# Two-layer recurrent and attention network with experts: attention weights and means moved into PSUM banks, orders beside the experts changed, fourteen tiles beside the scatter

**Profiler page.** One profiled execution on the slowest core, in us unless ns is written; L12 is line 12 of the kernel. 1 busy time (PEld: TensorE's weight loads), 2 busy tenths in 40 slices (PEclk: granted clock), 3 DMA queues, 4 the chain that ended last, 5 costly groups with the idle time before them and its releaser, 6 DMA issues.

```text
span 1104.9 us, 21652 instructions
## 1 busy us (share of the span) xinstructions
PE 905.9 (82%) x6507; PEld 787.5 (71%) x6508; DVE 792.5 (72%) x1524; ACT 495.5 (45%) x1439; POOL 567.8 (51%) x397
## 2 busy tenths in 40 slices
PE   0759999799999999954854888699998999988951
PEld 0335555499999999953833777588888888888840
DVE  6737777556666666649758999577777887777865
ACT  1326666443434343424611222355655656655622
POOL 0164555112222222233203888477787788887785
PEclk9889999899999999985556999799999999999975
DMA  9999000001111111124002111345545455545246
GB/s 255 233 222 134 26 26 29 15 26 37 36 36 33 36 31 32 36 67 98 1 0 79 38 43 39 77 116 139 135 132 147 130 139 150 142 128 147 77 116 189
DMA packets 117992, 98.67 MB, mean 89 GB/s; under 512 B 12121, under 2 KB 111333, under 8 KB 117920
## 3 DMA queue, kind: packets, MB, share of 16 engines
q1 hardware_dynamic: 108608, 80.84, 30.9%
q0 software_dynamic: 9312, 16.94, 4.9%
HBM read 65.76 MB, written 34.26 MB: 91 GB/s over the span
## 4 chain that ended last, share of the span: by engine, by line
PE 54%; POOL 11%; issue 11%; DVE 9%; DMA 7%; ACT 3%; SPq 3%; POOLq 0%; DVEq 0%; ACTq 0%
PE bank L1337 12%; PE bank L1348 11%; POOL xs L552 7%; PE bank L1458 5%; PE bank L1291 4%; PE bank L1292 4%; DMA gs<-work 3%; PE bank L1271 3%; DMA xs<-work 2%; PE bank L1398 2%; PE bank L1390 2%; DVE bank L1048 2%; POOL gs L557 2%; PE bank L1384 2%; SPq L420 2%
## 5 line engine op out<-in xcount | busy, mean ns | idle before, releaser
L534 POOL TENSOR_TENSOR work<-work 128x2048 f32<-128x2048 f32 x48 | 195.6, 4075 | 62.4 <-ACT work L724 42.5
L517 POOL DMA_INDIRECT gs<-work x72 | 71.1, 987 | 200.6 <-DVE work L971 196.4
L1458 PEld LDWEIGHTS bank<-ident,work 128*128 128x128 f32 x1024 | 117.7, 144 | 54.3 <-issue 37.1
L1458 PE MATMUL bank<-ident,work 128*128 128x128 f32 x1024 | 126.5, 278 | 29.8 <-DVE work L1080 21.4
L1041 DVE TENSOR_TENSOR work<-bank,work 128x2048 f32<-128x2048 f32 x64 | 146.0, 2282 | 0.2 <-ACT work L730 0.2
L1337 PE MATMUL bank<-work 128*128 128x128 f32 x1152 | 142.1, 277 | 0.0
L1348 PE MATMUL bank<-wts,work 128*128 x1152 | 140.2, 275 | 0.0
L1337 PEld LDWEIGHTS bank<-work 128*128 128x128 f32 x1152 | 136.3, 194 | 0.0
L1348 PEld LDWEIGHTS bank<-wts,work 128*128 128x128 f32 x1152 | 134.2, 192 | 0.0
L552 POOL DMA_INDIRECT xs<-wts,pos_i x64 | 82.9, 1295 | 37.7 <-issue 19.2
L557 POOL DMA_INDIRECT gs<-work x91 | 90.8, 998 | 21.0 <-issue 18.8
(11 more groups left out here) (216 smaller groups left out, 1864.4 us busy)
## 6 DMA issues: line engine op xcount, KB each, us to landing
work<-in_wl SPq DMA_DIRECT2D x182, 193.5 KB, 2.6
wts<-gs SPq DMA_DIRECT2D x16, 512.0 KB, 7.0
xs<-work SPq DMA_DIRECT2D x13, 458.5 KB, 13.7
work<-xs SPq DMA_DIRECT2D x91, 65.5 KB, 2.5
xs<-work SPq DMA_DIRECT2D x8, 580.5 KB, 12.7
work<-xs SPq DMA_DIRECT2D x72, 64.5 KB, 1.8
x_all<-in_x SPq DMA_DIRECT2D x8, 512.0 KB, 7.3
out<-x_all SPq DMA_DIRECT2D x16, 256.0 KB, 2.3
```

What stands on the lines that cost most here:

```text
L534: nc.gpsimd.tensor_tensor(av[g % 2].rearrange("p (g h d) -> p g h d", g=H, h=H), a_b, v_b, ALU.mult).then_inc(b_avp.sem, 1)
L1458: last = mm(banks[heads_bank(i)][:, t * P:(t + 1) * P], av[n % 2][:, g * P:(g + 1) * P], ident[:, :], is_transpose=True, start=(g == 0), s ...
```

**Starting point.**

| what | value |
|---|---|
| median of the runs | 1107.83 us |
| the profiled execution's own time | 1106.7 us |
| span of its trace | 1104.9 us |
| mean granted TensorE clock | 0.914 |
| busy PE, DVE, ACT, POOL | 905.9, 792.5, 495.5, 567.8 us |
| L552, GpSimd's scatters of the normalised rows | 64, mean 1295 ns |
| L1048, VectorE's scores (sum over a head's features) | 36, mean 2284 ns |
| L1041, VectorE's products | 64, mean 2282 ns |
| L534, GpSimd's weighing of the values | 48, mean 4075 ns |

**Computes.**

```python
xn = _layernorm(x)
# attention over the 16 heads of each token (8 features per head)
qkv = einsum('bnm,fm->bnf', xn, Wqkv).reshape(b, n, 16, 24)
q, k, v = split(qkv)
attn = softmax(einsum('bnhd,bngd->bnhg', q, k) / 8)
s = einsum('bnhg,bngd->bnhd', attn, v).reshape(b, n, 128) @ Wproj.T + bproj
# two of eight experts per token, three layers each
cw = top-2 of softmax(xn @ gate_w.T + gate_b), held against columns 0 and 1
for e in range(8):
    h = relu(xn @ w1[e] + b1[e]); h = relu(h @ w2[e] + b2[e]); h = h @ w3[e] + b3[e]
    out = out + cw[..., e:e+1] * h
x = x + s * silu(out)
```

**Modification.**

- `G1` goes from 16 to 14, so fourteen tiles run beside the scatter and fifty with the experts.
- The exponentials of tiles below G1 are written to PSUM banks 4 and 5 and read there by VectorE, for the denominators and for weighing the values; the parts of all these tiles go through bank 3, the heads' sums of all blocks through bank 7. TensorE waits for the last two of these weighings before it uses banks 4 and 5 for the experts.
- The means of layer 1's normalisation are written to and read from bank 7.
- With the experts, TensorE puts the heads' sum behind the first expert step in every fourth tile, and the parts behind it too, and transposes the parts back behind the second; ScalarE's order follows.
- GpSimd issues the expert scatters that have become ready before a tile's weighing and not behind the one before, and what is left at the end.

```diff
-G1 = 16
+G1 = 14
...
-    def heads_bank(i):
-        return 5 if i == 1 else 7
...
+        def weights_of(g):
+
+            return banks[4 + g % 2][:, 0:H * H] if g < G1 else A[g % 2]
...
 # GpSimd
-                a_b = A[g % 2].rearrange("p (h g) -> p g h", h=H).unsqueeze(3).to_broadcast([P, H, H, HD])
+                a_b = weights_of(g).rearrange("p (h g) -> p g h", h=H).unsqueeze(3).to_broadcast([P, H, H, HD])
...
-                weigh_v(g)
-                while sent <= min(steps(g)[-1] - 2 if steps(g) else NT2 - 1, NT2 - 1):
+                while sent <= (steps(g - 1)[-1] - 2 if steps(g - 1) else -1):
                     scatter2(sent)
                     sent += 1
+                weigh_v(g)
+            while sent < NT2:
+                scatter2(sent)
+                sent += 1
...
 # ScalarE
-                av_(A[g % 2], S[g % 2], ACT.Exp, scale=0.125).then_inc(b_a.sem, 1)
+                av_(weights_of(g), S[g % 2], ACT.Exp, scale=0.125).then_inc(b_a.sem, 1)
...
-                if 1 <= g <= NTILE and on_pe(g - 1):
+                if 1 <= g <= G1:
                     exps(g - 1)
-                if g < NTILE and on_pe(g):
+                if g < G1:
                     copy_parts(g)
                 for k in steps(g)[:1]:
                     expert_step(k)
+                if G1 < g <= NTILE and on_pe(g - 1):
+                    exps(g - 1)
+                if G1 <= g < NTILE and on_pe(g):
+                    copy_parts(g)
...
 # VectorE
-            def mean_var(t0, t1):
+            def mean_var(t0, t1, means=None):
...
-                link(v.tensor_scalar(mean, mean, 0.5, None, ALU.mult))
+                link(v.tensor_scalar(mean if means is None else means, mean, 0.5, None, ALU.mult))
...
-                mean_var(c * CH, (c + 1) * CH)
+                mean_var(c * CH, (c + 1) * CH, banks[7][:, c * CH:(c + 1) * CH])
...
-                a_b = A[g % 2].rearrange("p (h g) -> p g h", h=H).unsqueeze(3).to_broadcast([P, H, H, HD])
+                a_b = weights_of(g).rearrange("p (h g) -> p g h", h=H).unsqueeze(3).to_broadcast([P, H, H, HD])
...
-                v.tensor_tensor(oT1, banks[heads_bank(i)][:, :], rdT, ALU.mult).then_inc(b_oT.sem, 1)
+                v.tensor_tensor(oT1, banks[7][:, :], rdT, ALU.mult).then_inc(b_oT.sem, 1)
...
 # TensorE
+                if k in (1, 2):
+                    pe.wait_ge(b_avv.sem, b_avv.at(G1 - 3 + k, 1))
...
-                    pe.wait_ge(b_oT.sem, b_oT.at(i if i > 2 else i - 1, 0))
+                    pe.wait_ge(b_oT.sem, b_oT.at(i, 0))
...
-                for n in summed_in(g):
-                    sum_heads(n)
-                if g < NTILE and on_pe(g):
+                if g <= G1 + TB or g % TB != 2:
+                    for n in summed_in(g):
+                        sum_heads(n)
+                if g < G1:
                     sum_parts(g)
+                    parts_back(g)
                 for k in steps(g)[:1]:
                     expert_step(k)
-                if g < NTILE and on_pe(g):
-                    parts_back(g)
+                if g > G1 + TB and g % TB == 2:
+                    for n in summed_in(g):
+                        sum_heads(n)
+                if G1 <= g < NTILE and on_pe(g):
+                    sum_parts(g)
...
                 for k in steps(g)[1:]:
                     expert_step(k)
+                if G1 <= g < NTILE and on_pe(g):
+                    parts_back(g)
```

More of the change, by code:

```diff
@@ L734, in copy_parts @@
                 act.wait_ge(b_racc.sem, b_racc.at(sums_on_pe(g), 0))
-                av_(Rs[g % 2], banks[3 + g % 2 if g < G1 else 0][:, 0:2 * P], ACT.Copy).then_inc(b_rcp.sem, 1)
+                av_(Rs[g % 2], banks[3 if g < G1 else 0][:, 0:2 * P], ACT.Copy).then_inc(b_rcp.sem, 1)
             def spread_rd(i):
@@ L1023, in norms1 @@
                 link(v.reciprocal(rstd_all[:, t_], rstd_all[:, t_]))
-                v.scalar_tensor_tensor(nmr_all[:, t_], mv_all[:, t_, 0], -1.0, rstd_all[:, t_], ALU.mult, ALU.mult).then_inc(norm_ready, 1)
+                v.scalar_tensor_tensor(nmr_all[:, t_], banks[7][:, t_], -1.0, rstd_all[:, t_], ALU.mult, ALU.mult).then_inc(norm_ready, 1)
             gated_s(0)
@@ L1060, in denominators @@
                 dve.wait_ge(b_a.sem, b_a.at(g, 1))
-                own_at["den"] = own.add(v.tensor_reduce(den[:, g % TB * H:(g % TB + 1) * H], A[g % 2].rearrange("p (h g) -> p h g", h=H), X, ALU.add))
+                own_at["den"] = own.add(v.tensor_reduce(den[:, g % TB * H:(g % TB + 1) * H], weights_of(g).rearrange("p (h g) -> p h g", h=H), X, ALU.add))
             def weigh_v(g):
@@ L1423, in sum_parts @@
                     for d in range(HD):
-                        r = mm(banks[3 + g % 2 if g < G1 else 0][:, n * P:(n + 1) * P], p3[:, n * P:(n + 1) * P, d], ident[:, :],
+                        r = mm(banks[3 if g < G1 else 0][:, n * P:(n + 1) * P], p3[:, n * P:(n + 1) * P, d], ident[:, :],
                                is_transpose=True, start=(d == 0), stop=(d == HD - 1))
@@ L1455, in sum_heads @@
                 if t == 0 and i >= 1:
-                    pe.wait_ge(b_oT.sem, b_oT.at(i if i > 2 else i - 1, 0))
+                    pe.wait_ge(b_oT.sem, b_oT.at(i, 0))
                 for g in range(H):
-                    last = mm(banks[heads_bank(i)][:, t * P:(t + 1) * P], av[n % 2][:, g * P:(g + 1) * P], ident[:, :], is_transpose=True, start=(g == 0), stop=(g == H - 1))
+                    last = mm(banks[7][:, t * P:(t + 1) * P], av[n % 2][:, g * P:(g + 1) * P], ident[:, :], is_transpose=True, start=(g == 0), stop=(g == H - 1))
                 last.then_inc(b_os.sem, 1)
```

**Predicted.** It took the kernel as bound by GpSimd's 64 scatters, then a tile loop where TensorE, VectorE and GpSimd wait for one another. Terms -20, +13, -7 and -6 gave -20 us: 1088 us, range 1074 to 1099.

**Effect.** New time over old: 1.026, so slower.

| | before | after |
|---|---|---|
| median of the runs | 1107.46 us (1104.71 to 1109.47) | 1135.49 us (1134.67 to 1138.23) |
| span of the profiled execution | 1104.9 us | 1132.9 us |
| first expert transpose on TensorE starts | 700.96 us | 669.03 us |
| VectorE's last denominators start | 1060.12 us | 1092.29 us |

The ratio is 1.026 (95% interval 1.0235 to 1.0284): 28 us slower, where 20 us faster was forecast. The experts start 32 us earlier, and the loop over the tiles, now two tiles longer, gives back 64 us. The runs further down each stand against the kernel before as timed beside them, 1105.83 us for the first four and 1105.36 for the last two.

A forecast was written before the change was run, and what follows sets the result against it.

The forecast's parts named there:

- the loop's term: In the loop with experts, a third of TensorE's 15.7 us wait per 40 tiles was counted as gained: -6 us.
- The heads' sum behind the first expert step: On TensorE, an expert step placed before this sum would fill part of the wait for the heads' bank: -6 us.
- GpSimd's new order is the old one but for the last tiles: In GpSimd's queue, the reordered scatters and weighings were taken as nearly unchanged; no time was counted.
- The shorter scatter: GpSimd's 64 scatters, freed from VectorE's weighing, would fall from 1295 to 960 ns: 21 us, counted as -20.
- The means in PSUM: In the normalisation, moving the means out of SBUF was called small; no time was counted.
- Two tiles more behind the scatter: At the end, two more tiles run without experts at about 6.5 us each: +13 us.
- The gates that no longer wait for the last scatter and the reload: After the loop, the wait from 1062.44 to 1069.68 us would go away: -7 us.
- the start: Before the loop, the experts' first rows would come about 20 us earlier, and the 91 steps end that much earlier: -20.

The follow-up runs named there:

- the first four: Changed kernel with the parts' orders put back (1089.31 us), heads' sum put back (1120.66), scatters ahead of the weighing (1085.98); kernel before with late parts alone (1149.1).
- the last two: Changed kernel with only ScalarE's exponentials put back (1082.69 us), and with all orders of TensorE and ScalarE put back (1082.33 us).

**Why the prediction was wrong.**

**The main cause.** The change moved ScalarE's exponentials of every fourth tile, those whose sums go over TensorE, behind an expert step. With this one move undone and all else as changed, the kernel took 1082.69 us instead of 1135.49: it costs 53 us. With nothing but these exponentials, their copies and TensorE's part of the same sums put late in the kernel before, that one took 1149.1 us instead of 1105.83. In the trace of the change the scores of such a tile are ready at 870.27 us and the exponentials start at 874.02, because ScalarE first waits for TensorE in the expert step. GpSimd's weighing waits 5.72 us for them (1.99 with the exponentials put back), and two scatters wait behind the weighing. VectorE then waits 2.86 us for a scatter to free its buffer, and TensorE 4.79 us for VectorE. Every four tiles take 34.66 us instead of about 30. With only those scatters issued ahead of the weighing the kernel took 1085.98 us, although the exponentials stayed late: the delay reaches the loop through GpSimd's queue.

**The step that failed** is the loop's term, "the other engines are nearly as full, so I count a third of it (-6)". It priced only the wait that the change takes away on TensorE, and never asked what the move on ScalarE delays. The observation was there: TensorE, VectorE and GpSimd each nearly full and waiting for one another, which is just where a delay that passes from one queue to the next is paid in full. Instead of -6 us the new orders of TensorE and ScalarE brought +53: with all of them undone and the rest as changed the kernel took 1082.33 us.

**The heads' sum behind the first expert step** was to gain 6 us. It gained nothing: with every order as before the kernel took 1082.33 us, with only the exponentials put back 1082.69. TensorE's wait for the heads' bank fell from 20.8 to 4.3 us between these two, and its wait for the experts' buffers rose from 4.5 to 21.4.

**"GpSimd's new order is the old one but for the last tiles"** was right: tile by tile the two programs issue the same sequence of weighings and scatters. But an unchanged queue was taken for a harmless one, when a later input at its head holds up all that stands behind it. The Trainium skill says in "Perfetto Trace Analysis", section "Tensor Engine Instruction (MATMUL, LD_WEIGHTS)", that VectorE, ScalarE and GpSimd work strictly first in, first out; the traces agree, in that the scatters start at 878.74 us, behind a weighing that started only at 874.54.

**The shorter scatter (21 us, counted as -20)**, no longer held up by VectorE's weighing once one input of that lies in PSUM, was right in mechanism and size: 1295 to 959 ns on average over 64, which is 21.5 us. The scatter from which this was read ended 0.92 us after VectorE's next product had begun, not 0.95.

**The means in PSUM, called small,** were mis-sized: 1705 to 166 ns on average for eight operations, and the normalisation ended 10.5 us earlier. So the experts' first rows came 32 us earlier and not 20.

**Two tiles more behind the scatter (+13)** took 13 to 16 us. With every order of TensorE and ScalarE as before, the first expert transpose came 34.1 us earlier than in the kernel before (666.85 against 700.96) and the last denominators 20.6 us earlier (1039.48 against 1060.12), so fifty tiles took 13.5 us more than forty-eight. With only the exponentials put back it was 16.3 us (666.71 and 1042.22). The parts of the forecast's 6.5 us a tile, a product, the scores and four short operations, add up to 6.25.

**The gates that no longer wait for the last scatter and the reload (-7)** gave about 4. VectorE's wait before its first gate fell from 8.54 us to 1.19, but it came back in part. VectorE's timeline near the end, kernel before, first gates of each group:

```profile
1069.68 0.70 DVE L1093 SCALAR_TENSOR_TENSOR bank<-bank,wts 128x512 f32<-128x512 f32 x1 [8.54 <-ACT bank L783]
...
1083.72 0.70 DVE L1093 SCALAR_TENSOR_TENSOR bank<-bank,wts 128x512 f32<-128x512 f32 x1 [4.04 <-ACT bank L783]
```

The same in the kernel after:

```profile
1094.49 0.70 DVE L1102 SCALAR_TENSOR_TENSOR bank<-bank,wts 128x512 f32<-128x512 f32 x1 [1.19 <-ACT bank L792]
...
1101.64 0.70 DVE L1102 SCALAR_TENSOR_TENSOR bank<-bank,wts 128x512 f32<-128x512 f32 x1 [3.07 <-ACT bank L792]
...
1111.70 0.70 DVE L1102 SCALAR_TENSOR_TENSOR bank<-bank,wts 128x512 f32<-128x512 f32 x1 [4.04 <-ACT bank L792]
```

1.19 + 3.07 us in place of 8.54 are 4.3 us less; from the last denominators to the end it is 44.8 us before and 40.6 after.

The traces' sum closes: -31.9 (start) + 64.1 (loop) - 4.2 (end) = 28.0 us, the difference of the two spans. Without the late exponentials it is -34.2 + 16.3 - 5.9 = -23.8 us, so the forecast of -20 would have been near for the rest of the change. That would have been luck in part: the start gave 14 us more than forecast, and the loop (+16.3 where +13 - 6 = +7 was forecast) took 9 us more.

**What to carry to other kernels.**

When a change reorders an engine that is not the bottleneck, follow each moved operation to its reader, and then to all that stands behind that reader in its queue. In this loop, where TensorE was about nine tenths and VectorE and GpSimd about four fifths busy and each waited for the others, a few microseconds of delay that one queue passed on to the next were not absorbed; they came back once a period. A wait that a reorder removes is worth only what the loop does not spend at the next wait: try every move of a bundled change alone, since here the move of one operation hid a gain of 23 us (1082.69 against 1105.36).

**What was not expected of the hardware.**

An operation on 8 columns took 2.17 to 2.30 us beside GpSimd's additions, and 166 ns once one of its two inputs came from PSUM. VectorE's weighing held GpSimd's scatters in the same way: they took up to 2.69 us each beside it before, and 0.96 us on average (1.05 at most) after, with the weighing itself unchanged at 2.28 us. That a lone input in PSUM frees the other engine, at no cost to the operation that reads it, was worth 32 us ahead of the loop. No run moved these inputs alone: in the kernel before with only its orders changed the scatters still averaged 1295 ns, in every run with the inputs in PSUM 959 to 962, and only scatters begun during a weighing had been long.
